# A fifth neighbour in the gather of the few nodes of a graph layer, and another order of work in its first two groups

## The diff under test

The few nodes' picks get a third level (the fifth neighbour of a chunk). The second few tile now holds two levels: in each of its banks the fourth neighbour of chunk q and the fifth of chunk q + 4 are accumulated into one sum, so it has 48 matmuls for 24. A node with at least four neighbours in both chunks of such a pair would add two features; GpSimd looks for one (`shared`, `both`), and where a group has one, the few nodes are shut for that group and all neighbours from the third on become items. Items begin at the sixth neighbour of a chunk. From group 2 on, the few nodes are numbered after tile 5 instead of 6 and their picks are made after tile 6; the row of nodes comes one tile later. In group 0 the degrees of group 1 are turned after tile 6 and all of group 1 is numbered after tile 7; loads are reordered. The last group has its own end: the part of the linear layer that doesn't need the maxima comes first, and one VectorE operation replaces the ReLU on ScalarE and the addition on GpSimd.

```diff
-STATIC = 4
+LEVELS = 3
+STATIC = WHOLE + LEVELS
...
 # sync: loads
-            sp.dma_start(xs[:, 2:4, :, :], x_g[:, 2:4, :, :]).then_inc(x_in, 16)
...
-            load_adj(2)
...
             load_rows(0)
+            sp.dma_start(xs[:, 2:4, :, :], x_g[:, 2:4, :, :]).then_inc(x_in, 16)
             turn_adj(1)
-            load_adj(3)
+            load_adj(2)
...
 # gpsimd: count_chunks
+                g_.tensor_scalar(shared[:], in_chunk[:], float(STATIC - 1), None, ALU.is_ge).then_inc(counting, 1)
+                pool.wait_ge(counting, COUNT_OPS * g + 4)
+                g_.tensor_tensor(both[:], shared[:, 0, :], shared[:, 1, :], ALU.mult).then_inc(counting, 1)
...
 # tensor: gather_few
                 for q in range(NQ):
                     to = got[(NQ + n) % 2][:, q // HQ, (q % HQ) * C:(q % HQ + 1) * C]
-                    for part in range(PARTS):
-                        made = nc.tensor.matmul(to, few_pick[:, n, q, :], hpart[:, (k // 2) % 2, q, part, :],
-                                                start=(part == 0), stop=(part == PARTS - 1))
+                    held = [(0, q)] if n == 0 else [(1, q), (2, (q + HALF) % NQ)]
+                    for level, chunk in held:
+                        for part in range(PARTS):
+                            made = nc.tensor.matmul(to, few_pick[:, level, chunk, :], hpart[:, (k // 2) % 2, chunk, part, :],
+                                                    start=(level < 2 and part == 0), stop=(level != 1 and part == PARTS - 1))
                 made.then_inc(got_done, 1)
...
+            def finish_last(g):
+                pe.wait_ge(hT_done, g + 1)
+                nc.tensor.matmul(misc[:].rearrange("p (t c) -> p t c", t=NT), ones_b[0:PARTS, :],
+                                 b_parts[:].unsqueeze(1).to_broadcast([PARTS, NT, C]), start=True, stop=False)
+                for t in range(NT):
+                    nc.tensor.matmul(misc[:, t * P:(t + 1) * P], hT[:, g % 2, t * P:(t + 1) * P], w_t[:, 0, :], start=False, stop=False)
+
+                spread_few(g)
+                pe.wait_ge(agg_done, g + 1)
+                for t in range(NT):
+                    last = nc.tensor.matmul(misc[:, t * P:(t + 1) * P], agg[:, g % 2, t * P:(t + 1) * P], w_t[:, 1, :],
+                                            start=False, stop=(t == NT - 1))
+                last.then_inc(fin_done, 1)
...
 # tensor: order
-                number_at = (0, 1, 3, 4) if k > 0 else (4, 5, 6, 7)
+                number_at = ((7, 7, 7, 7), (2, 3, 4, 5))[k] if k < 2 else (0, 1, 3, 4)
...
                         if i == 2:
-                            row_of_degrees(1)
+                            turn_h(0)
...
+                        if i == 6:
+                            row_of_degrees(1)
...
-                    if i == (6 if k > 0 else 7):
+                    if i == (7, 6, 5)[min(k, 2)]:
                         number_few(k)
...
 # vector
+            def last_output(g):
+                dve.wait_ge(fin_done, g + 1)
+                wait(dve, out_st[g % 2], 16 * (g // 2))
+                v.scalar_tensor_tensor(y[:, g % 2, :, :].rearrange("p t c -> p (t c)"), misc[:], 0.0,
+                                       xs[:, g % XB, :, :].rearrange("p t c -> p (t c)"), ALU.max, ALU.add).then_inc(last_out, 1)
...
-                    if i == (6 if k > 0 else 7):
-                        few_picks(k, 0)
-                    if i == 7:
-                        few_picks(k, 1)
+                    if i == (7, 7, 6)[min(k, 2)]:
+                        for n in range(LEVELS):
+                            few_picks(k, n)
```

More of the change, by code:

```diff
@@ L85, in gnn_layer @@
         few_rank = sb("few_rank", [P, NQ, P], BF16)
-        few_pick = sb("few_pick", [P, FEW, NQ, P], BF16)
+        few_pick = sb("few_pick", [P, LEVELS, NQ, P], BF16)
         few_max = sb("few_max", [P, FEW, C], F32)
@@ L98, in gnn_layer @@
         tile_of = sb("tile_of", [HALF * NT, NT], BF16)
-        not_any = sb("not_any", [1, P], BF16)
-        too_many = sb("too_many", [1, P], BF16)
+        too_many = sb("too_many", [P, P], BF16)
         long_b = sb("long_b", [1, 2], BF16)
@@ L127, in gnn_layer @@
         ones_b = sb("ones_b", [P, P], BF16)
-        level_neg = sb("level_neg", [P, P + 2], F32)
+        level_neg = sb("level_neg", [P, P + 3], F32)
         one_t = sb("one_t", [P, 1], F32)
@@ L142, in gnn_layer @@
         over = sb("over", [HALF * NT, 2, P], BF16)
+        shared = sb("shared", [HALF * NT, 2, P], BF16)
+        both = sb("both", [HALF * NT, P], BF16)
         most = sb("most", [HALF * NT, 2], F32)
@@ L220, in gnn_layer @@
         y_done = sem("y_done")
+        last_out = sem("last_out")
         out_st = [sem("out_st0"), sem("out_st1")]
@@ L229, in gnn_layer @@
         KEY_OPS = 7
-        COUNT_OPS = 3
+        COUNT_OPS = 5
         LOWS = 4
@@ L233, in gnn_layer @@
         CONSTS = 8
-        FEW_CONSTS = 8
+        FEW_CONSTS = 6
         block = ctx.enter_context(nc.Block())
@@ L254, in wait_taken, with spread_to @@
                 eng.wait_ge(max_done, OWN * k + i)
+        def spread_to(k):
+            return misc[:] if k + 1 < G else prefix[:, 0, :]
         def wait_apart(eng, s, v):
@@ L321, in store @@
             def store(g):
-                sp.wait_ge(y_done, g + 1)
+                if g + 1 < G:
+                    sp.wait_ge(y_done, g + 1)
+                else:
+                    sp.wait_ge(last_out, 1)
                 sp.dma_start(out_g[:, g, :, :], y[:, g % 2, :, :]).then_inc(out_st[g % 2], 16)
             load_rows(0)
+            sp.dma_start(xs[:, 2:4, :, :], x_g[:, 2:4, :, :]).then_inc(x_in, 16)
             turn_adj(1)
-            load_adj(3)
+            load_adj(2)
             for k in range(G):
-                if k + 2 < G:
+                if 2 <= k < G - 2:
                     turn_adj(k + 2)
+                turn_chosen(k)
+                turn_few(k)
+                if k == 1:
+                    load_adj(4)
+                if k + 1 < G:
+                    load_rows(k + 1)
+                if k < 2:
+                    turn_adj(k + 2)
+                    load_adj((3, 5)[k])
+                elif k + 4 < G:
+                    load_adj(k + 4)
                 if k == 0:
@@ L368, in _ @@
             g_.memset(keep_neg[:], -float(KEEP)).then_inc(consts, 1)
-            g_.iota(level_neg[:], pattern=[[-1, P + 2]], base=-int(MARK), channel_multiplier=0,
+            g_.iota(level_neg[:], pattern=[[-1, P + 3]], base=-int(MARK), channel_multiplier=0,
                     allow_small_or_imprecise_dtypes=True).then_inc(consts, 1)
@@ L441, in make_keys @@
                 pool.wait_ge(places_read, g + 1)
+                g_.tensor_scalar(shut[:], shut_key[:], float(LEVELS) / NQ, None, ALU.mult).then_inc(key_step, 1)
+                pool.wait_ge(key_step, KEY_OPS * g + 1)
                 g_.tensor_tensor(extra[:], counts[:], shut[:].to_broadcast([1, NQ]), ALU.add).then_inc(key_step, 1)
-                g_.tensor_scalar(shut_key[:], shut[:], float(NQ) / (STATIC - WHOLE), None, ALU.mult).then_inc(key_step, 1)
                 pool.wait_ge(key_step, KEY_OPS * g + 2)
@@ L454, in make_keys @@
                 g_.tensor_tensor(keys[:], keys[:], shut_key[:].to_broadcast([1, NQ]), ALU.add).then_inc(key_step, 1)
+            set_few()
             rest_of_h(0)
@@ L459, in _ @@
             rest_of_h(1)
-            set_few()
+            third_part(1)
             count_chunks(0)
             for k in range(G):
-                if k > 0:
-                    load_few(k)
-                if k + 1 < G:
+                load_few(k)
+                if k == 0:
+                    rest_of_h(2)
+                    split_b()
+                elif k + 1 < G:
                     third_part(k + 1)
                 make_keys(k)
[L468 to L471, removed]
                 if k > 0:
@@ L475, in _ @@
                     count_chunks(k + 1)
-                if k + 2 < G:
+                if 0 < k < G - 2:
                     rest_of_h(k + 2)
-            add_x(G - 1)
         @block.scalar
@@ L601, in select @@
                         key = act.value_load(more[0:1, g % 2, bass.ds(t, 1)], min_val=0, max_val=2 * NQ * (P - WHOLE) + 2 * NQ - 1)
-                        first = STATIC - (STATIC - WHOLE) * ((key // NQ) % 2)
+                        first = STATIC - LEVELS * ((key // NQ) % 2)
                         with act.Fori(0, key // (2 * NQ)) as level:
@@ L620, in _ @@
                 even_ranks(q)
-            normalise(1)
+                normalise(1, [q // 2])
             first_part(1)
+            second_part(1)
             for t in range(NT):
                 zero_one(1, t)
[L625 to L629, removed]
             for k in range(G):
-                if k > 0:
-                    start_maxima(k)
                 if k == 0:
+                    turned_h(0)
                     deviation(2)
-                    few_zero_one(0)
+                    normalise(2)
```

(118 more changed lines are left out.)

15 lines of the change are left out of this document (2 added, 13 removed).

## The computation

```python
_a = bernoulli(key, 0.00195312, (8, 1024, 1024))
adj = _a | swapaxes(_a, -1, -2) | eye(1024)           # int32
h = maximum(layernorm(x), 0)                          # x: (8, 1024, 128) f32
vals, idx = top_k(where(adj != 0, -arange(N), -inf), 25)
feats = where(valid[..., None], h[idx], -inf)
agg = feats.max(axis=2)                               # with 0 as well where degree <= 25
out = x + relu(concat([h, agg]) @ W + b)              # W: (256, 128)
```

## Where the time went without the edit

| what | value |
| --- | --- |
| time, median of 3 runs | 521.72 us (519.5 to 531.13) |
| profiled execution: time, span | 522.95 us, 521.1 us |
| TensorE matmul busy | 391.7 us (75%) |
| VectorE busy | 336.6 us (65%) |
| ScalarE busy | 305.1 us (59%) |
| GpSimd busy | 159.1 us (31%) |
| mean granted TensorE clock | 0.882 |
| chain that ended last | TensorE 55%, issue 19%, ScalarE 7%, its queue 6%, VectorE 6% |

### Profiler output for the unedited kernel

One profiled execution on the slowest core, in us unless ns is written; L12 is line 12 of the kernel. 1 busy time (PEld: TensorE's weight loads), 2 busy tenths in 40 slices (PEclk: granted clock), 3 DMA queues, 4 the chain that ended last, 5 costly groups with the idle time before them and its releaser, 6 DMA issues.

```text
span 521.1 us, 9252 instructions
## 1 busy us (share of the span) xinstructions
PE 391.7 (75%) x2497; PEld 211.6 (41%) x2497; DVE 336.6 (65%) x769; ACT 305.1 (59%) x530; POOL 159.1 (31%) x257
## 2 busy tenths in 40 slices
PE   0663587796948859986596796958887979898854
PEld 0121344444424415544343454534644444545522
DVE  2551487577747727786286577748788668769722
ACT  5752676667665675765756667675766564542240
POOL 2333233142413303433023142412424342433100
PEclk9976899699978958999599699969999889999965
DMA  9999586659393634688338258483798723130300
GB/s 252 326 283 180 166 158 200 106 94 262 88 228 90 183 81 93 185 171 232 47 90 250 42 128 229 122 193 92 225 142 254 112 63 92 43 72 22 91 1 21
DMA packets 122313, 74.35 MB, mean 143 GB/s; under 512 B 95378, under 2 KB 112019, under 8 KB 122259
## 3 DMA queue, kind: packets, MB, share of 16 engines
q1 hardware_dynamic: 119954, 65.29, 52.7%
q0 software_dynamic: 2304, 8.39, 5.5%
HBM read 46.27 MB, written 4.19 MB: 97 GB/s over the span
## 4 chain that ended last, share of the span: by engine, by line
PE 55%; issue 19%; ACT 7%; ACTq 6%; DVE 6%; DMA 4%; POOL 1%; SPq 1%; DVEq 0%; POOLq 0%
PE got L793 27%; PE prefix L695 7%; PE got L818 6%; ACT off_by L591 3%; PE misc L875 3%; PE misc L876 3%; PE prefix L847 2%; ACTq L601 2%; PE misc L829 2%; ACT pick_more L594 2%; DMA last_row<-rank 2%; DMA adj_i<-in_adj_dram 1%; DVE chosen L1012 1%; DVE acc L1049 1%; DVE pick_low L969 1%
## 5 line engine op out<-in xcount | busy, mean ns | idle before, releaser
L793 PE MATMUL got<-pick_low,hpart 128*128 128x512 bf16 x768 | 195.3, 393 | 3.1 <-DVE pick_low L969 1.5
L1049 DVE TENSOR_TENSOR acc<-acc,got 128x1024 f32<-128x1024 f32 x112 | 136.1, 1216 | 64.3 <-PE got L793 61.8
L793 PEld LDWEIGHTS got<-pick_low,hpart 128*128 128x128 bf16 x768 | 74.4, 101 | 91.8 <-issue 17.9
L505 ACT CAST rank<-prefix 128x1024 bf16<-128x1024 f32 x60 | 60.4, 1007 | 51.6 <-PE prefix L695 25.4
L847 PE MATMUL prefix<-pick_more,part_more 128*128 x81 | 36.2, 579 | 53.3 <-ACT pick_more L594 50.9
L818 PE MATMUL got<-hpart,few_pick 128*128 128x128 bf16 x768 | 58.8, 244 | 14.3 <-DVE few_pick L977 14.3
L492 ACT ACTIVATE adj_a<-adj_i 128x1024 bf16<-128x1024 uint32 x64 | 67.2, 1051 | 1.2 <-DMA adj_i<-in_adj_dram 1.0
L695 PE MATMUL prefix<-maskT,tri_rank 128*128 128x512 bf16 x128 | 41.3, 403 | 28.7 <-issue 24.6
L1063 DVE TENSOR_TENSOR acc<-acc,prefix 128x512 f32<-128x512 f32 x27 | 18.6, 688 | 67.9 <-PE prefix L847 67.9
L818 PEld LDWEIGHTS got<-hpart,few_pick 128*128 128x128 bf16 x768 | 53.2, 111 | 18.3 <-DVE acc L1049 14.7
L396 POOL TENSOR_TENSOR hrest<-h,hpart 128x512 f32<-128x512 f32 x16 | 18.6, 1160 | 121.4 <-ACT hpart L526 121.4
(11 more groups left out here) (115 smaller groups left out, 537.5 us busy)
## 6 DMA issues: line engine op xcount, KB each, us to landing
adj_i<-in_adj_dram SPq DMA_DIRECT2D x15, 2048.0 KB, 8.8
out_dram<-y SPq DMA_DIRECT2D x16, 256.0 KB, 9.1
xs<-in_x_dram SPq DMA_DIRECT2D x14, 256.0 KB, 8.9
adj_i<-in_adj_dram SPq DMA_DIRECT2D x4, 512.0 KB, 6.5
maskT<-adj_a SPq DMA_TRANSPOSE x64, 3.9
xs<-in_x_dram SPq DMA_DIRECT2D x1, 512.0 KB, 9.3
last_row<-rank SPq DMA_DIRECT2D x32, 4.0 KB, 1.8
few_i<-in_adj_dram,node_at POOLq DMA_INDIRECT x16, 4.6
```

Of the source, the lines that this page charges most:

```text
L505: nc.scalar.copy(rank[:, g % 2, PAIR * i:PAIR * (i + 1), :], prefix[:]).then_inc(rank_done, PAIR)
L793: made = nc.tensor.matmul(bank, hpart[:, (k // 2) % 2, chunk, part, :], pick[:, level, chunk, :], start=(first and part == 0), stop=(last ...
L1049: v.tensor_tensor(acc[:, k % 2, :, :], acc[:, k % 2, :, :], got[i % 2][:], ALU.max).then_inc(max_done, 1)
```

## A guess before measuring

TensorE was taken to set every group's pace, except where an item makes it wait for ScalarE. Terms: 522 - 79 + 26 - 8 - 7 - 3 = 451 us; predicted 450 us, between 434 and 468, chance of faster 0.95.

## Timing with the edit

Run time went down by 8.0%.

The changed kernel takes 479.68 us (median of 4 runs, 477.66 to 480.49), the kernel before 521.6 us beside it: ratio 0.9203, 95% interval 0.9158 to 0.9248. It is 8% faster, where 14% was forecast. The profiled execution's span fell from 521.1 to 478.2 us.

What follows compares the result with a forecast made beforehand.

Steps and rivals of the forecast that it cites:

- the gain of the new order: Numbering, group 0 and last group: -8 us for few picks, -7 us in group 0, -3 us at the end.
- The fifth neighbour's own terms: Items and second few tiles: -79 us for 24 of 27 items removed, +26 us for 24 matmuls added per tile.
- 24 items go, about -79 us: Items, mostly TensorE waiting for the one-hot matrix: 24 of 27 go, at 3.3 us each, about -79 us.
- -7 us in group 0, from a wait of 11.9 us for group 1's degrees: Group 0: the 11.9 us wait leaves the middle of the tiles, numbering still needs the same load; -7 us.
- -8 us, the wait for few picks goes as numbering comes a tile sooner: TensorE's wait for few picks, 14.3 us, mostly goes because numbering comes a tile sooner: -8 us.
- +26 us for 24 more matmuls: Each second few tile on TensorE's path: 24 more matmuls, at most 29 us, taken as 26 us for a higher clock.
- 23.9 us a group: All groups: the period claimed to go with the forecast sum of 451 us, near 23.9 us.
- -3 us at the end: Last group: its shorter end saves 3 us.
- The rival, a group shut by two chunks with four neighbours each: Shut groups: some 17 items bring back 56 us; two such, no start gain, about 535 us; called unlikely.
- the gain at the start: Group 0: the -7 us counted for the wait for group 1's degrees.
- VectorE and the transposes: Groups in a row: lesser risk that these can't hold 24 us over many groups, giving 465 to 475 us.

## Afterwards

### Why the prediction was wrong

The main cause of the gain is the fifth neighbour in the few tiles: it takes away 23 of 27 items, and with it alone, in the old order of work, the kernel took 478.95 us beside 524.95 us (ratio 0.9139), as much as the whole change (0.9203). The new order of work alone made the kernel slower, 548.86 us beside 523.91 us. The direction and this mechanism were forecast; the time, 450 us and at most 468, was missed by 30 us.

The step that failed most is the gain of the new order. The prediction counted -8 us for the picks, -7 us in group 0 and -3 us at the end, -18 us together, and put at nothing what the order does to an item and to the loop of the few nodes' loads. Beside the fifth neighbour the order gained nothing (ratio 0.9203 with it, 0.9139 without). The fifth neighbour's own terms, -79 and +26 us, make -53 us, and alone it gave -46 us. By the terms of the sum:

- **"24 items go, about -79 us": mis-sized, some 10 us.** 23 went, and three of the 4 left aren't 3.3 us each. In groups 2 to 14, items were worth 377.0 - 13 x 23.3 = 74 us for 21 items before; the three left there take 341.7 - 13 x 24.7 = 21 us, 7 us each. So 53 us went, where 18 items at 3.3 us are 59, and the item that stayed against the count is another 3 us. It isn't that the last items of a group are dear in themselves: with the fifth neighbour alone, in the old order, the same three groups took 27.7 to 29.3 us, where groups without items took 24.5 to 26.7; in the changed kernel they took 31.0 to 32.3 us. The change put the long flag behind the copy of the turned h, ahead of the item (ScalarE's order isn't in the part of the diff that is shown): TensorE waits 4.8 to 5.1 us where single items had 2.1 to 3.0 us, and in group 4 it then works at a granted clock of 0.58, so that the second few tile takes 4.5 us for 2.85. With ScalarE's order put back, the kernel took 473.29 us (ratio 0.9025) and such a group 2 us less. What makes up the rest is only read from traces: the register read that starts an item took 0.89 us in the median for 0.28 us (0.40 us with ScalarE's order put back), 1.0 us of the wait had been a wait for the picks, and the lower clock stayed.
- **The clock is in the kernel before, too.** Groups with one item took 26.4 and 26.1 us where TensorE had waited 2.5 and 2.1 us, and 30.3 us where it had waited 2.96 us and the clock then was 0.50 (from 425.9 to 430.2 us). The Trainium skill, page "TensorE: Matmul & The Clock Gate", section on HAM oscillation, describes a loop whose waits for a DMA let the clock fall again in every round; here the wait is for ScalarE and comes once in a group, and the trace agrees, with 0.58 behind the wait and 1.00 in a group without items.
- **"-7 us in group 0, from a wait of 11.9 us for group 1's degrees": a misread row.** That wait is TensorE's first, at the start of the kernel, for the first load; it is still 11.7 us after. The kernel before starts its first such matmul at 11.9 us, as its trace shows (ns min/median/max, first and last start us):

```profile
L704 PE MATMUL small<-id_f,degree_most x6: 270/371/421, 11.9 to 50.2; 128*1 128x128 f32 x6
```

  It turned group 1's degrees at 28.3 us without a wait. The long stall of group 0 stands in another row, 8.5 us ahead of the second pair of chunks that is numbered for group 1:

```profile
28.33 0.38 PE L704 MATMUL small<-id_f,degree_most 128*1 128x128 f32 x2
...
49.10 1.01 PE L695 MATMUL prefix<-maskT,tri_rank 128*128 128x512 bf16 x2 [8.54 <-issue]
```

  Group 0 did end 7.5 us sooner (63.4 us for 70.9, one item less), so the number came out near by luck, but group 1 grew from 31.5 to 36.1 us though two items went: it waits there 3.5 us for the few nodes' indices, 3.9 us for group 3's degrees and 2.1 us for a row of ranks that landed 6.7 us after its issue behind a 2 MB load, and its few tiles run slow. Together -3 us, where about -14 us were counted (-7 and three items, less two longer tiles). The old order with the fifth neighbour ends the two groups at 98.7 us, the new one at 99.4 us. The Trainium skill, page "DMA: Bandwidth & Descriptors", section on queues, rings and completion order, says that a DMA engine takes a ring's descriptors in order; the late row fits it, but no run moved that load, so this cause of the 6.7 us is argued, not shown.
- **"-8 us, the wait for few picks goes as numbering comes a tile sooner": it moved.** It fell from 14.3 to 3.0 us, but the nodes' row was put a tile later, and TensorE now waits 22.4 us for the few nodes' transposed mask. In group 15 that wait, 2.48 us, and the slow tile behind it ate most of what two items less had saved. With the row a tile sooner again the kernel took 461.74 us (ratio 0.881), inside the range that was forecast, and groups without items 23.3 to 24.2 us for 24.1 to 25.2. The loop from row to load to transpose to numbering was not followed in the prediction, though the change moved both of its ends.
- **"+26 us for 24 more matmuls": a little too much** in the new order. Without them the span was 17.7 us shorter, 1.1 us a group. In the old order groups without items grew by more, from 23.1 to 25.7 us on the mean; some of it is a low clock at the start of the longer ones, and why it fell there is open. The terms gave 23.4 + 18/16 = 24.5 us for a group without items, and 24.7 us came; the text's "23.9 us a group" was a slip.
- **"-3 us at the end": right**, 11.1 to 6.8 us from the last join.

By place, with an item at 3.3 us, a longer tile at 1.6 and the picks at -0.5 a group, the span came out some 28 us over the sum: about 12 us in groups 0 and 1, 10 us in groups 2 to 14, 5 us in group 15 and 3 us for the fourth item left, less 1 us at the end.

The rival, a group shut by two chunks with four neighbours each, didn't occur: 4 items in all. Its price was added up wrong: two such groups at 56 us each, without the gain at the start, would have come to 570 us and not 535. VectorE and the transposes held 23.6 us over several groups in a row, with the row of nodes a tile sooner.

### What to carry to other kernels

Price a new order of work by a run of its own: the same order cost 25 us beside 27 items, where TensorE's wait for them grew from 50.9 to 74.1 us, and nothing beside 4. Look at what the new order puts ahead of a rare item on its own engine. When a consumer is moved sooner and its source later in one change, follow the whole loop between them; here one tile was worth 4% of the time. Before a total wait is spent in a sum, look up when its longest single wait happened.

### What the runs showed of the hardware

TensorE's clock behind a wait isn't told by the length of that wait alone. In the kernel before, items behind waits of 2.10 and 2.49 us ran at a granted clock of 1.00 (0.82 us for three matmuls), items behind waits of 2.27 and 2.40 us at 0.50 (1.46 us). With the fifth neighbour alone a wait of 2.82 us was still followed by 48 matmuls in 2.85 us; waits of 2.96 and 4.91 us were followed by a clock of 0.50 and 0.58 (2.74 us for 24 matmuls, 4.53 us for 48). A register read on ScalarE took 0.28 us in the median before and 0.89 us after; with the fifth neighbour alone all four took 0.28 to 0.29 us, one of them while the DMA engines' busy share was 1.02, where it was 0.87 to 0.98 around the three slow reads of the changed kernel. Busy DMA engines alone thus don't slow it; what does was not tried.
